# Encoder attention: GpSimd's head-mask products begin after VectorE's half of the masked keys

**Profiler page.** One profiled execution on the slowest core, in us unless ns is written; L12 is line 12 of the kernel. 1 busy time (PEld: TensorE's weight loads), 2 busy tenths in 40 slices (PEclk: granted clock), 3 DMA queues, 4 the chain that ended last, 5 costly groups with the idle time before them and its releaser, 6 DMA issues. The chain is left out here.

```text
span 5426.4 us, 95520 instructions
## 1 busy us (share of the span) xinstructions
PE 4358.4 (80%) x32090; PEld 3582.8 (66%) x32090; DVE 2447.3 (45%) x5962; ACT 1784.6 (33%) x4803; POOL 1985.0 (37%) x2093
## 2 busy tenths in 40 slices
PE   7888877979999996007888888898888888895881
PEld 5767767977888885005666666676666666675881
DVE  4555545752222222335663366625663366524113
ACT  2333333431122221004443344424443344421330
POOL 0000004552222223764554355534553355531115
PEclk8888888999999998556778877796778877795995
DMA  1000000006666664220000000000000000002552
GB/s 36 16 16 18 18 11 19 0 19 201 204 209 213 211 204 138 51 45 1 0 0 8 10 0 0 0 7 10 0 0 7 10 0 0 0 0 89 171 171 73
DMA packets 113904, 296.66 MB, mean 55 GB/s; under 512 B 31946, under 2 KB 55530, under 8 KB 113714
## 3 DMA queue, kind: packets, MB, share of 16 engines
q1 hardware_dynamic: 83458, 243.82, 13.7%
q0 software_dynamic: 30384, 52.05, 4.5%
HBM read 262.29 MB, written 33.48 MB: 55 GB/s over the span
## 5 line engine op out<-in xcount | busy, mean ns | idle before, releaser
L806 DVE TENSOR_TENSOR ex_inter<-ex_gu,ex_sg 116x192 f32<-116x192 f32 x512 | 150.5, 352 | 682.6 <-ACT ex_sg L767 682.6
L683 POOL DMA_INDIRECT ex_xe<-x_rows,ex_ids x192 | 191.7, 999 | 686.3 <-PE ex_pT L695 622.8
L710 PE MATMUL ex_gu<-ex_xT,ex_wgu 128*116 128x192 f32 x2048 | 367.1, 333 | 15.6 <-DVE ex_xT L800 13.1
L710 PEld LDWEIGHTS ex_gu<-ex_xT,ex_wgu 128*116 128x116 f32 x2048 | 328.3, 180 | 52.1 <-issue 51.2
L1405 POOL TENSOR_TENSOR ba_cd<-ba_cT,ba_own 96x588 f32<-96x588 f32 x256 | 337.8, 1338 | 10.0
L1069 PE MATMUL ba_p<-ba_kd,ba_qT 96*64 96x294 f32 x1024 | 224.9, 571 | 133.4 <-issue 105.0
L1394 POOL TENSOR_TENSOR ba_E<-ba_E,ba_eye 128x588 f32<-128x588 f32 x128 | 178.6, 1396 | 410.3 <-ACT ba_E L1346 410.3
L767 ACT ACTIVATE ex_sg<-ex_gu 116x192 f32<-116x192 f32 x512 | 127.8, 336 | 514.9 <-PE ex_gu L715 514.9
L1238 DVE TENSOR_TENSOR ba_kd<-ba_kT,ba_own 96x588 f32<-96x588 f32 (+1 forms) x256 | 241.6, 982 | 109.5 <-ACT ba_kT L1318 109.5
L1124 PEld LDWEIGHTS ba_p<-ba_V,ba_PT 128*64 128x64 f32 x3072 | 243.8, 184 | 47.3 <-issue 35.7
L1157 PE MATMUL ba_p<-keep_XT,lw_wi 97*128 (+3 forms) x768 | 271.5, 510 | 2.1 <-issue 2.1
(11 more groups left out here) (303 smaller groups left out, 10393.7 us busy)
## 6 DMA issues: line engine op xcount, KB each, us to landing
ex_wgu<-wgu SPq DMA_DIRECT2D x128, 696.0 KB, 5.7
ex_wdn<-wdn SPq DMA_DIRECT2D x64, 768.0 KB, 4.7
mx_cur<-wa SPq DMA_DIRECT2D x57, 675.0 KB, 4.2
slot_out<-ex_ys SPq DMA_DIRECT2D x64, 288.0 KB, 4.8
la_xp<-xp SPq DMA_DIRECT2D x32, 294.0 KB, 2.9
moe_out<-mx_ob SPq DMA_DIRECT2D x57, 96.0 KB, 4.1
mx_w<-w SPq DMA_DIRECT2D x1, 4608.0 KB, 14.1
slot_token<-rt_token,rt_into POOLq DMA_INDIRECT x192, 2.1
```

The lines of the kernel that those rows point to most:

```text
L683: pool.indirect_dma_start(b["xe"][:, i % 2, c, :], None, d["x_flat"], bass.IndirectOffsetOnAxis(ap=ids[:, 3 * i + c:3 * i + c + 1], axis=0 ...
L710: pe.matmul(bank[half][f], w[:, at:at + FC], x[:, 0, :], start=half == 0, stop=False)
L806: dve.tensor_tensor(b["inter"][:, at, f, :], p["gu"][0:FC, 512 * f + CAP:512 * f + 2 * CAP], b["sg"][:, f, :], ALU.mult).then_inc(inter[f], 1)
```

**Old kernel.**

| what | value |
|---|---|
| median of three runs | 5423.31 us (5417.52 to 5424.22) |
| the profiled execution's own time | 5428.21 us |
| its span | 5426.4 us |
| mean granted TensorE clock | 0.822 of full speed |
| TensorE matmuls busy | 4358.4 us, 80% of the span |
| VectorE busy | 2447.3 us, 45% |
| ScalarE busy | 1784.6 us, 33% |
| GpSimd busy | 1985.0 us, 37% |

**Computes.**

```python
q = heads(x @ Wq[i] + bq[i])
k = heads(x @ Wk[i] + bk[i])
v = heads(x @ Wv[i] + bv[i])
c = heads(x @ Wc[i] + bc[i])
cn = jnp.linalg.norm(c, axis=-1, keepdims=True)
denom = cn * jnp.swapaxes(cn, -1, -2)
s1 = 1.0 - jnp.einsum('bhld,bhrd->bhlr', c, c) / denom + eye
p1 = jax.nn.softmax(s1, axis=-1)
s2 = jnp.einsum('bhld,bhrd->bhlr', q, k) * scale
p2 = jax.nn.softmax(s2, axis=-1)
p = BETA * p1 + (1.0 - BETA) * p2
ctx = jnp.einsum('bhlr,bhrd->bhld', p, v)
```

**Change tried.** GpSimd waits for one more semaphore, `kd0`, before it writes `cT` and `cd` of a step. No operation, buffer or order of instructions changes on any engine.

```diff
--- before.py
+++ after.py
@@ -1398,6 +1398,7 @@
 
                     pool.wait_ge(s["rn"], A)
                     pool.wait_ge(s["c"], A)
+                    pool.wait_ge(s["kd0"], A)
                     pool.wait_ge(s["s1_ps"], A - 1)
                     pool.tensor_tensor(b["cT"][:, :, 0:PAIR], b["c"][:], b["rn"][:].rearrange("p (a r) -> p a r", a=2), ALU.mult).then_inc(s["cT"], 1)
                     pool.wait_ge(s["cT"], A)
```

**Estimate beforehand.** The prediction took TensorE's wait for late keys, and the clock fall after it, as the price: 2.98 us a step, some 30 steps in four layers, about 358 us saved, 5065 us; with a few falls 5085 us, range 5040 to 5345.

**Outcome.** The edit saved 2.9% of the run time.

| | before | after |
|---|---|---|
| median of four runs, us | 5423.77 | 5265.35 (5246.49 to 5273.24) |
| ratio, 95% interval | | 0.9705 (0.9678 to 0.9732) |
| span of the profiled execution, us | 5426.4 | 5244.7 |
| mean granted TensorE clock of that span | 0.822 | 0.842 |
| second attention, first to last keys, us | 421.5 | 382.7 |

The kernel is faster by 158 us. Most of it lies in the four attentions. From the first keys to the last, 31 steps, the profiled executions differ there by 46.7, 38.8, 35.7 and 39.2 us: 160.5 of the 181.7 us between their spans. (The profiled execution of the kernel after is the quickest of its four, so the spans lie further apart than the medians.)

The account below looks back on a forecast made before the run.

Parts of the forecast that it names:

- That the overlap opens TensorE's gap ahead of the second scores, and the wait closes it: Attention loop: keys end 1.4 us earlier without GpSimd's overlap, so TensorE's idle shrinks from 1.75 to about 0.4 us.
- the case of 5550 us: Rival: clock still falls and rises less often; with GpSimd's later products, a microsecond a step; slower by over 0.2%: chance 0.07.
- That a step takes 10.67 us once the clock stays up, and the kernel then 5065 us: Attention at 2.4 GHz: every step takes 10.67 us, not 13.65 on average, saving about 358 us.
- If the clock stays at 2.4 GHz ... I hold the first for likelier: Attention loop: TensorE's clock staying up, 5065 us, held likelier than its falling as before; few falls left over gave 5085 us.
- If the clock falls as before, only the 1.4 us of every second step remain, some 85 us or less, near 5340 us: Attention loop, less likely case: clock falls unchanged, so only the earlier keys gain, 1.4 us every second step.
- its two cases: TensorE's clock in attention either stays at 2.4 GHz, 5065 us, or falls as before, near 5340 us.
- the likeliest case, 5085 us: Whole kernel: clock stays at 2.4 GHz in attention, 5065 us, with a few falls left over, 5085 us.

**Why the prediction was right on the overlap and wrong on the clock.**

The main cause of the gain is that the keys end earlier. Where GpSimd's mask products ran beside VectorE's key products, in 60 of 128 steps, the keys took 2.62 us; with the added wait they take 1.24 us in all 128 steps. TensorE's second scores, which wait for the keys, then start 1.34 us after VectorE began and not 2.71. Four runs carry this. With the wait put only ahead of the two mask products the keys took 1.65 us and the kernel 5307.8 us, between 5423.8 and 5265.4. With the wait in place but the keys written twice nothing overlapped, the keys ended late again, and the kernel took 5557.5 us. And with TensorE's idle time filled, so that its clock stayed up, the kernel took 5207.0 us with the overlap and 5056.2 us without, 11.94 and 10.77 us a step. So the change is worth nearly the same with the clock held up (150.9 us) and with the clock left to fall (158.4 us): it took the overlap's price away, and most of what the falls cost is still there.

- **That the overlap opens TensorE's gap ahead of the second scores, and the wait closes it: right.** It was put at 1.75 us shrinking to about 0.4; it measured 0.37 us. GpSimd's later products cost TensorE close to nothing, as foreseen: with the clock held up a step took 10.77 us, where the fast step before took 10.67; so the case of 5550 us did not come.
- **That a step takes 10.67 us once the clock stays up, and the kernel then 5065 us: right.** With three unread products put into the wait for `P` the clock stayed at 1.00 and the kernel took 5054.5 us.
- **"If the clock stays at 2.4 GHz ... I hold the first for likelier": the step that failed.** The prediction held it for likelier that the clock no longer falls, which gave its 5085 us. It took the gap ahead of the second scores for the whole reason of the falls, and left out a second one a little earlier: TensorE waits for VectorE's `P`, the softmax weights, before it transposes them, 0.8 us at the longest before and 1.0 after. The change doesn't shorten that wait, and with it the clock still falls: the second attention ran at a mean of 0.79 of full speed after, 0.74 before. Filling the wait for `P` alone took the changed kernel from 5265.4 to 5054.5 us, so those falls cost it about 210 us. Whether the 0.37 us that is left ahead of the scores has to come on top of that wait was not run.
- **"If the clock falls as before, only the 1.4 us of every second step remain, some 85 us or less, near 5340 us": mis-sized.** The clock fell on, but not as before. In layer one a step that holds a fall went from 16.63 to 13.75 us, 2.9 us and not 1.4: the scores start 1.37 us earlier, as put, and the clock is down for 10.2 us and not 13.7. Over the second attention the time on the slow clock went from about 219 to 161 us. Why the slow stretches became shorter stays open. An estimate from these runs: 60 overlapped steps at 1.17 us are 70 us of the 158, and the other 88 us came through less time at the slow clock. The direct 1.17 us is shown by the two kernels with TensorE's idle time filled; the split of the 158 us is worked out and not measured by itself.
- The range, 5040 to 5345 us, held the time, between its two cases and at neither; the likeliest case, 5085 us, was off by 180 us.

On the falls: idles of 0.99 and 0.37 us, with short transposes between them, were followed by a fall in the trace of the kernel after. The Trainium skill, page "TensorE: Matmul & The Clock Gate", section "A second HAM failure mode: psum-queue depth-cycling", says that short idles of TensorE between groups of matmuls can make its clock go to and fro. The trace agrees.

On the overlap, the single instructions (shortest, mean and longest in ns, start of the first and of the last), before and after:

```profile
L1238 DVE TENSOR_TENSOR ba_kd<-ba_kT,ba_own x2: 1166/1346/1525, 2724.0 to 2725.1; 96x588 f32<-96x588 f32 x1, 96x392 f32<-96x392 f32 x1
L1405 POOL TENSOR_TENSOR ba_cd<-ba_cT,ba_own x2: 1487/1532/1578, 2724.7 to 2726.2; 96x588 f32<-96x588 f32 x2
```

```profile
L1238 DVE TENSOR_TENSOR ba_kd<-ba_kT,ba_own x2: 557/658/759, 2628.3 to 2629.0; 96x588 f32<-96x588 f32 x1, 96x392 f32<-96x392 f32 x1
L1406 POOL TENSOR_TENSOR ba_cd<-ba_cT,ba_own x2: 1164/1166/1167, 2630.5 to 2631.6; 96x588 f32<-96x588 f32 x2
```

In the overlap the two engines' ends alternate: VectorE's first product ends near 2725.2, GpSimd's first near 2726.2, VectorE's second near 2726.7, GpSimd's second near 2727.7. From one end to the next it is 1.0, 0.4 and 1.0 us, a little under what the instruction that ends takes alone (1.17, 0.56 and 1.17 us). The Trainium skill, page "SBUF — State Buffer", section "SBUF: two separate sides", says that VectorE, with two inputs in SBUF, and GpSimd take a shared pair of ports in turn, a whole instruction at a time, and don't share its bandwidth. The trace fits: the instructions end one at a time, by turns of the engines.

**What to carry to other kernels.**

Price an overlap of VectorE and GpSimd by what each of them does to the engine that waits, and let the one on the path go first: here the wait costs GpSimd 1.8 us of idleness, which nobody waits for, and gives TensorE 1.4 us. When a gain hangs on the clock staying up, list every idle stretch of TensorE in the fast step, not only the one that the change closes; products that nobody reads, put into one stretch, tell cheaply whether filling it is enough. Judge a step's worth at both clock levels, since a step that alternates hides the direct price behind the slow one.

**What the runs showed of the hardware.**

Extra work made the kernel faster: three unread products a step, 1.16 us of TensorE, took the changed kernel from 5265.4 to 5054.5 us, because they kept the granted clock of the attention at 1.00. Once the clock had fallen it stayed at 0.50 for a long time although the records show TensorE busy throughout: from about 2606.6 to 2616.8 us in the windows of the kernel after, with 2.00 us busy in every 2.00 us. In the second attention, apart from a longer one at its beginning, every slow stretch of the kernel before lasted 13.7 us, and those of the kernel after 10.2 or 13.7 us. Which work brought it back isn't settled by these runs.
